# First attention of a small vision tower: the class row as column 129 of an image's second tile, values on two bank pairs, another order on ScalarE

### What does this kernel compute?

```python
qkv = x @ w_qkv                                  # 192 -> 3 * 12 * 64
dots = einsum('bhid,bhjd->bhij', q, k) * scale[None, :, None, None]
se = dots.mean(axis=1, keepdims=True)
dots = where(diag, -inf, dots)
_, idx = top_k(dots, int(n * 0.75))              # n = 257: 192 are kept
keep = zeros(...).at[bi, hi, ii, idx].set(True)
dots = where(keep, dots, -inf) + se
attn = softmax(dots, axis=-1)
out = einsum('bhij,bhjd->bhid', attn, v)
return out.transpose(0, 2, 1, 3).reshape(b, n, h * dh) @ w_out + b_out
```

### What does the change do?

The probabilities of the class row ride along with the second tile of their image. `PT` and `pcT` have 129 columns; on odd tiles ScalarE copies the class row's transposed probabilities into column 129, `attend` and `attend_class` work on 129 columns, and `output` copies 129 columns, so that `class_out` on TensorE and VectorE is dropped. `values` alternates between banks 6/7 and 4/5; the values of tiles 2 and 3 move behind `prepare(3)`. The class queries come before `prepare(2)`. On ScalarE the copy `negC` comes ahead of the exponentials of tile 0 and `queries(3)` among them; in search 3 the exponentials of tile 2 stand between the rounds, and part of tile 1 is taken out ahead of it. `class_mask` on VectorE follows `select(1)` and no longer `select(2)`. On GpSimd `logits(3)` follows `normalise(2)`. The projections of tiles 0 and 1 stand before `extract(2)`.

```diff
--- before.py
+++ after.py
-        PT = sb("PT", [P, 2, 4, P])
-        pcT = take(NC0, P)
+        PT = sb("PT", [P, 2, 4, P + 1])
+        pcT = take(NC0, P + 1)
         seb = sb("seb", [P, 2, NT])
         negC = take(NC0, NT)
         WC = take(NC0, NT)
         XC = take(NC0, NT)
-        Oc = take(P, B * C0, H)
...
@@ -576,11 +572,12 @@
             logits(1)
             for t in range(1, QT):
                 beyond(t - 1)
-                if t >= 2:
-                    logits(t)
+                if t == 2:
+                    logits(2)
                 if t + 1 < QT:
                     deviation(t + 1)
                 normalise(t - 1)
+            logits(3)
 
             pool.wait_ge(s_xz, 16)
             pool.wait_ge(s_pos, 1)
...
@@ -639,9 +636,10 @@
                     i.then_inc(s_kps, 1)
 
             def values(n, lhs, m):
+                at = 6 - 2 * (n % 2)
                 for half in range(2):
                     for k in range(KD):
-                        i = mm(bank[0:m, 6 + half, 0:IN0 // 2], lhs[:, k],
+                        i = mm(bank[0:m, at + half, 0:IN0 // 2], lhs[:, k],
                                wq0[:, k, 2 * IN0 + half * 384:2 * IN0 + half * 384 + 384], k == 0, k == KD - 1)
                 i.then_inc(s_vps, 1)
 
@@ -697,23 +695,25 @@
                 mm(bank[r, 4, 0:P], Ls[t % 2][:, :, NP], ident).then_inc(s_ptps, 1)
 
             def attend(t, c):
+                w = P + t % 2
                 pe.wait_ge(s_pt, t * (GR + 1) + c + 1)
                 if t and c == 0:
                     pe.wait_ge(s_ot, t)
                 for k in range(2):
                     for g in range(2):
                         hd = 2 * c + g
-                        i = mm(bank[HD0 * g:HD0 * (g + 1), 6 + c // 3, (c % 3) * P:(c % 3 + 1) * P],
-                               v0[:, 2 * (t // 2) + k, hd * HD0:(hd + 1) * HD0], PT[:, c % 2, 2 * g + k, :],
+                        i = mm(bank[HD0 * g:HD0 * (g + 1), 6 + c // 3, (c % 3) * w:(c % 3 + 1) * w],
+                               v0[:, 2 * (t // 2) + k, hd * HD0:(hd + 1) * HD0], PT[:, c % 2, 2 * g + k, 0:w],
                                c % 3 == 0 and k == 0, False, skip_group_check=True)
                 i.then_inc(s_av, 1)
 
             def attend_class(t):
+                w = P + t % 2
                 r = slice(ROW1 * (t // 2), ROW1 * (t // 2) + H)
                 pe.wait_ge(s_pt, (t + 1) * (GR + 1))
                 pe.wait_ge(s_vcb, 1)
                 for c in range(C0):
-                    i = mm(bank[:, 6 + c // 3, (c % 3) * P:(c % 3 + 1) * P], vcb[r, c * P:(c + 1) * P], pcT[r, :],
+                    i = mm(bank[:, 6 + c // 3, (c % 3) * w:(c % 3 + 1) * w], vcb[r, c * P:(c + 1) * P], pcT[r, 0:w],
                            False, c % 3 == 2, skip_group_check=True)
                 i.then_inc(s_otps, 1)
 
@@ -744,21 +744,12 @@
                 pe.wait_ge(s_nc, 1)
                 mm(bank[0:NC0, 6, 0:NT], mix, negC).then_inc(s_lc, 1)
 
-            def class_out():
+            def class_probs():
                 pe.wait_ge(s_pcn, 1)
                 for k in range(2):
                     i = nc.tensor.transpose(bank[:, 2, k * NC0:(k + 1) * NC0], XC[:, k * P:(k + 1) * P],
                                             ident[0:NC0, 0:NC0])
                 i.then_inc(s_pctps, 1)
-                pe.wait_ge(s_pct, 1)
-                for b in range(B):
-                    r = slice(ROW1 * b, ROW1 * b + H)
-                    for c in range(C0):
-                        o = bank[:, 1 + 2 * b, c * H:(c + 1) * H]
-                        for k in range(2):
-                            mm(o, v0[:, 2 * b + k, c * P:(c + 1) * P], PCT[:, k, r], k == 0, False)
-                        i = mm(o, vcb[r, c * P:(c + 1) * P], pcc[r, :], False, True)
-                i.then_inc(s_ocps, 1)
 
             def project(t):
                 for c in range(C0):
@@ -772,34 +763,35 @@
             pe.wait_ge(s_se, 2)
             keys(1)
             for v in range(2):
-                if v:
-                    pe.wait_ge(s_vev, v)
                 values(v, xT[:, :, cols(v)], P)
-            pe.wait_ge(s_vev, 2)
+            pe.wait_ge(s_vev, 1)
             values(2, xc0, NC0)
-            for v in range(2, 4):
-                pe.wait_ge(s_vev, v + 1)
-                values(v + 1, xT[:, :, cols(v)], P)
+            pe.wait_ge(s_vev, 3)
+            class_queries()
             pe.wait_ge(s_kev, 2 * C0)
             prepare(2)
-            pe.wait_ge(s_vev, 5)
-            class_queries()
             class_scores()
             prepare(3)
+            pe.wait_ge(s_qev, 4)
+            values(3, xT[:, :, cols(2)], P)
             pe.wait_ge(s_lc, 2)
+            values(4, xT[:, :, cols(3)], P)
+            pe.wait_ge(s_vev, 5)
             extract(0)
+            pe.wait_ge(s_se, 4)
+            class_probs()
             extract(1)
-            pe.wait_ge(s_se, 4)
-            class_out()
+            pe.wait_ge(s_ot, 2)
+            pe.wait_ge(s_pct, 1)
+            project(0)
+            project(1)
             extract(2)
             pe.wait_ge(s_ot, 3)
-            pe.wait_ge(s_otc, 1)
-            for t in range(3):
-                project(t)
+            project(2)
             extract(3)
             pe.wait_ge(s_ot, QT)
-            for t in range(3, TILES):
-                project(t)
+            project(3)
+            project(4)
 
...
@@ -1074,7 +1066,8 @@
 
             def values(n, out, p):
                 act.wait_ge(s_vps, n + 1)
-                copy(out.rearrange("p (a n) -> p a n", a=2), bank[0:p, 6:8, 0:384]).then_inc(s_vev, 1)
+                at = 6 - 2 * (n % 2)
+                copy(out.rearrange("p (a n) -> p a n", a=2), bank[0:p, at:at + 2, 0:384]).then_inc(s_vev, 1)
 
             def queries(t):
                 act.wait_ge(s_qps, t + 1)
@@ -1111,20 +1104,28 @@
                 act.wait_ge(s_ptps, t * (GR + 1) + c + 1)
                 if t or c >= 2:
                     act.wait_ge(s_av, t * GR + c - 1)
-                copy(PT[:, c % 2].rearrange("p a n -> p (a n)"), bank[:, 4 + c % 2, :]).then_inc(s_pt, 1)
+                i = copy(PT[:, c % 2, :, 0:P], bank[:, 4 + c % 2, :].rearrange("p (a n) -> p a n", a=4))
+                if t % 2:
+                    at = ROW1 * (t // 2) + 2 * c
+                    act.wait_ge(s_pct, 1)
+                    i = copy(PT[:, c % 2, :, P].rearrange("p (g k) -> p k g", g=2), PCT[:, :, at:at + 2])
+                i.then_inc(s_pt, 1)
 
             def turned_class(t):
                 r = slice(ROW1 * (t // 2), ROW1 * (t // 2) + H)
                 act.wait_ge(s_ptps, (t + 1) * (GR + 1))
                 if t:
                     act.wait_ge(s_otps, t)
-                copy(pcT[r, :], bank[r, 4, 0:P]).then_inc(s_pt, 1)
+                i = copy(pcT[r, 0:P], bank[r, 4, 0:P])
+                if t % 2:
+                    i = copy(pcT[r, P:P + 1], XC[r, NP:NT])
+                i.then_inc(s_pt, 1)
 
             def output(t):
                 act.wait_ge(s_otps, t + 1)
-                at = (t // 2) * NT + (t % 2) * P
-                copy(OT0[:, :, at:at + P].rearrange("p (a c) n -> p a c n", a=2),
-                     bank[:, 6:8, 0:3 * P].rearrange("p a (c n) -> p a c n", c=3)).then_inc(s_ot, 1)
+                at, w = (t // 2) * NT + (t % 2) * P, P + t % 2
+                copy(OT0[:, :, at:at + w].rearrange("p (a c) n -> p a c n", a=2),
+                     bank[:, 6:8, 0:3 * w].rearrange("p a (c n) -> p a c n", c=3)).then_inc(s_ot, 1)
 
             keys(0)
             queries(0)
@@ -1144,8 +1145,6 @@
             for v in range(2):
                 values(v, v0[:, v, :], P)
             values(2, vcb, NC0)
-            for v in range(2, 4):
-                values(v + 1, v0[:, v, :], P)
 
             count(1, 0)
             queries(2)
@@ -1156,34 +1155,53 @@
                 if r < 3:
                     pair(2, 2 * r)
             mean(2)
-            for hd in range(H):
+            act.wait_ge(s_ncps, 1)
+            copy(negC, bank[0:NC0, 7, 0:NT]).then_inc(s_nc, 1)
+            for hd in range(8):
+                exponentials(0, hd)
+            queries(3)
+            for hd in range(8, H):
                 exponentials(0, hd)
             count(1, NRND)
-            act.wait_ge(s_ncps, 1)
-            copy(negC, bank[0:NC0, 7, 0:NT]).then_inc(s_nc, 1)
             act.wait_ge(s_lc, 1)
             copy(XC, bank[0:NC0, 6, 0:NT]).then_inc(s_lc, 1)
-            queries(3)
             for c in range(GR):
                 pair(3, c)
             mean(3)
 
-            for t in range(2, QT):
-                count(t, 0)
-                for r in range(1, NRND):
-                    turned(t - 2, 2 * r - 2)
-                    turned(t - 2, 2 * r - 1)
-                    count(t, r)
-                turned_class(t - 2)
-                output(t - 2)
-                for hd in range(H):
-                    exponentials(t - 1, hd)
```

(66 more changed lines are left out.)

### What did one profiled run look like?

One profiled execution on the slowest core, in us unless ns is written; L12 is line 12 of the kernel. 1 busy time (PEld: TensorE's weight loads), 2 busy tenths in 40 slices (PEclk: granted clock), 3 DMA queues, 4 the chain that ended last, 5 costly groups with the idle time before them and its releaser, 6 DMA issues.

```text
span 813.2 us, 10685 instructions
## 1 busy us (share of the span) xinstructions
PE 550.0 (68%) x3692; PEld 421.8 (52%) x3692; DVE 310.9 (38%) x1105; ACT 222.2 (27%) x708; POOL 124.3 (15%) x157
## 2 busy tenths in 40 slices
PE   2968687514497862998899347979956755566545
PEld 1735355303386661898889335959944311133323
DVE  6288467998944242011111045643344300010001
ACT  1363655635613310333343121412223000000000
POOL 0041826764810004000000300000000000000000
PEclk9969978655556955899999757955555777877787
DMA  8300000010000196788998110000000499999993
GB/s 207 109 0 1 1 1 1 1 26 6 0 1 0 32 427 181 203 245 221 260 244 240 48 32 1 1 0 0 0 2 0 158 428 428 427 421 422 415 422 150
DMA packets 54522, 117.17 MB, mean 144 GB/s; under 512 B 7484, under 2 KB 36696, under 8 KB 50392
## 3 DMA queue, kind: packets, MB, share of 16 engines
q1 hardware_dynamic: 53592, 115.18, 40.5%
q0 software_dynamic: 896, 1.58, 0.6%
HBM read 111.04 MB, written 5.71 MB: 144 GB/s over the span
## 4 chain that ended last, share of the span: by engine, by line
PE 45%; DMA 20%; DVE 15%; ACT 8%; issue 5%; SPq 4%; POOL 2%; DVEq 0%; POOLq 0%; ACTq 0%
PE bank L602 40%; DMA arena<-in_fc 13%; DMA OT<-expert_rows 6%; ACT arena L1100 3%; PE bank L945 2%; DVE arena L1400 2%; ACT L L1107 1%; POOL expert_rows L589 1%; DVE arena L1476 1%; POOL L L595 1%; DVE L L1676 1%; PE bank L609 1%; PE bank L836 1%; SPq L518 1%; PE bank L690 1%
## 5 line engine op out<-in xcount | busy, mean ns | idle before, releaser
L602 PE MATMUL bank<-arena,L 128*32 128x192 f32 x768 | 50.8, 446 | 36.3 <-DMA arena<-in_fc 36.3
L602 PE MATMUL bank<-arena,v 128*32 128x384 f32 x384 | 44.9, 634 | 34.4 <-DMA arena<-in_fc 34.4
L1211 ACT ACTIVATE OT<-bank,b1c 128x128 f32<-128x128 f32 x138 | 40.6, 365 | 99.9 <-PE bank L602 99.9
L602 PEld LDWEIGHTS bank<-arena,L 128*32 128x32 f32 x768 | 31.6, 151 | 55.2 <-DMA arena<-in_fc 39.1
L602 PEld LDWEIGHTS bank<-arena,v 128*32 128x32 f32 x384 | 14.3, 139 | 65.4 <-DMA arena<-in_fc 38.6
L602 PE MATMUL bank<-arena,qf 64*128 64x257 f32 (+1 forms) x144 | 36.0, 503 | 15.0 <-ACT qf L1055 8.4
L602 PE MATMUL bank<-v,L 96*128 96x257 f32 x96 | 38.8, 552 | 8.9 <-DVE L L1676 8.9
L602 PE MATMUL bank<-xT,wq 96*128 96x128 f32 (+5 forms) x224 | 42.4, 352 | 1.3 <-ACT xT L1055 0.8
L1620 DVE COPY OT<-bank 96x256 f32<-96x256 f32 x23 | 9.7, 421 | 87.4 <-PE bank L836 87.4
L602 PEld LDWEIGHTS bank<-xT,wq 96*128 96x128 f32 (+1 forms) x224 | 36.9, 220 | 7.8 <-issue 2.4
L602 PE MATMUL bank<-PT,v 128*64 128x128 f32 x192 | 20.2, 344 | 30.7 <-ACT PT L1055 30.7
(11 more groups left out here) (316 smaller groups left out, 1107.7 us busy)
## 6 DMA issues: line engine op xcount, KB each, us to landing
arena<-in_fc SPq DMA_DIRECT2D x64, 1152.0 KB, 11.5
v<-in_w1e SPq DMA_DIRECT2D x12, 576.0 KB, 4.8
w2e<-in_w2e SPq DMA_DIRECT2D x12, 576.0 KB, 5.5
L<-in_w1e SPq DMA_DIRECT2D x11, 576.0 KB, 4.8
neg<-in_w2e SPq DMA_DIRECT2D x11, 576.0 KB, 5.9
expert_rows<-hb SPq DMA_DIRECT2D x1, 2208.0 KB, 13.1
OT<-expert_rows SPq DMA_DIRECT2D x23, 96.0 KB, 5.1
expert_out<-neg SPq DMA_DIRECT2D x23, 96.0 KB, 2.5
```

The costliest lines, as they stand in the source:

```text
L602: return nc.tensor.matmul(o, l, r, start=start, stop=stop, **kw)
L1211: nc.scalar.activation(hT[n % 2][:, m, :], bank[:, 2 * (n % 2) + m // 3, (m % 3) * P:(m % 3 + 1) * P], ACT.Gelu, bias=b1c[:, n, m:m + 1]). ...
```

### How long did it take before?

| | before |
|---|---|
| median of three runs | 817.64 us |
| profiled execution, own time | 815.07 us |
| its span in the trace | 813.2 us |
| busy in the span: PE / DVE / ACT / POOL | 550.0 / 310.9 / 222.2 / 124.3 us |
| share of the chain that ended last: PE / DMA / DVE / ACT | 45 / 20 / 15 / 8% |
| mean granted TensorE clock | 0.743 of full |

### Did it help?

Run time went down by 6.2%.

The changed kernel takes 769.37 us (median of five runs, 764.9 to 807.51) against 817.64 us; the ratio is 0.9384, with a 95% interval of 0.9347 to 0.942. In a second set it took 769.49 us against 814.9 us, a ratio of 0.9427 (0.938 to 0.9474). It is 48 us faster, where 31 us were forecast.

The account below looks back on a forecast made before the run. No single engine was taken as the bound: VectorE's chain of searches, with TensorE and ScalarE pieces, sets the first attention's end. 4 + 9 + 3 + 10 + 6 - 1 = 31 us, from 817.6 to 787 us; range 775 to 801.

Parts of the forecast that it names:

- Everything later follows it, so I count what its end moves.: Whole kernel: all stages follow the first attention, so only the shift of its end was counted, 31 us.
- Search 2 sooner by 4 us: Start of the first attention: most of search 1's gain is lost to exponentials waiting and the class mask; about 4 us remain.
- its first marks: GpSimd, start of the first attention: logits of tile 1 and first four marks can start only about 2 us sooner.
- The gain by the end of search 1: VectorE no longer waits for the class queries until 110.0 us, so search 1 ends some 12 us sooner.
- Another 9 us for the class mask: Middle of the first attention: without the class mask behind select 2, search 3 gains another 9 us.
- 3 us for search 3: With the exponentials of tile 2 inside its rounds, search 3 ends 3 us sooner still.
- About 10 of the 17.9 us of class products: End of the first attention: the class product goes; VectorE had some 7 us of work under it, so about 10 count.
- 6 us for two projections: End of the first attention: two of three projections (9.04 us together) move into search 3, saving 6 us.
- 1 us for the small copies: The 129th column costs some dozen small copies, 1 us lost.
- The sum: First attention's terms together: 4 + 9 + 3 + 10 + 6 - 1 = 31 us.

### Why was the forecast right on the first attention and too small on the whole?

The main cause of the measured 48 us is a shorter first attention, about 31 us, most of it because the class mask now comes ahead of search 2 and no class products stand at the end of search 3. It ends at 249.2 and not 281.5 us, and 1.4 us of that difference were there ahead of anything that was changed. Another 16 us come in the second attention, which the diff does not touch: in the trace of a quick execution of the changed kernel (765.14 us) it runs at a mean granted clock of 0.81 and not 0.64, in 66.7 us and not 82.7.

- **"Everything later follows it, so I count what its end moves."** This is the step that failed. It took the 532 us behind the first attention as fixed, where they are not. In six of nine executions of the changed kernel the total lay near 767 us, and the trace of one has 514 us there, 18 us less, 16 of them in the second attention. The range of 775 to 801 us was built on the same step and missed for it.
- **Search 2 sooner by 4 us.** It was 6.1 us, or 4.7 without the 1.4 us from ahead of the change. The reasons were those named: GpSimd's logits and marks held the start (its first marks came 3.6 us sooner, 2.2 without the same 1.4, against 2 forecast), ScalarE waited 5.2 us for the class scores, and the class mask, 8.6 us, now stands ahead of search 2. The gain by the end of search 1 was put too high, at 12 us: the selection behind it ended 10.4 us sooner (133.3 to 122.9 us), 9.0 without the 1.4.
- **Another 9 us for the class mask, 3 us for search 3.** It was 9.4 us between the starts of searches 2 and 3, and 2.2 us more by the end of the last selection (17.7 us sooner in all).
- **About 10 of the 17.9 us of class products.** It was 9.6 us: the last masking began 27.3 us sooner. VectorE had waited 10.91 us for these products. Two runs show why the full 17.9 us was the wrong price: with the products put back but the mask kept early, they ran inside search 3 and the end of the first attention moved by 1.1 us, of which 0.7 were there ahead of the edit; with the mask put back too, it moved by another 20.0 us, of which 3.5 were there ahead of it. The 16.5 us left are the 8.6 us of the mask and 7.4 us in which VectorE waited for the products. So it is the early class mask that frees this time; once it is early, the 129th column is worth about 0.4 us in these traces.
- **6 us for two projections, less 1 us for the small copies.** With the projections alone put back the stretch from the output of tile 2 to the end of the first attention grew by 4.6 us. In the change itself TensorE's piece went from 9.04 to 4.21 us and not to a third: the one projection left runs wholly at a granted clock of 0.50, while of the three of before the last two had mostly had more (5.1 us at 0.81 behind 4.1 us at 0.50).
- **The sum.** 32.3 us measured at the end of the first attention, 30.9 without the 1.4 us from ahead of the change, against 31 forecast. At like levels the totals say the same: the middle level went from about 817 to 786 us (31 us), the high one from about 836 to 807 (29 us), the low one from 796 (a single execution) to about 767 (29 us).

What the median has beyond that is the share of executions at each level: the changed kernel was at the low one in six of nine, the kernel before in one of 34. In ten traces of the two kernels and their variants, the second attention took 66.7 and 65.6 us at 0.81 and 0.82 in the two quickest executions (765.14 us, and 774.33 us with the 1.4 us of delay behind the first attention), and 82.7 to 86.3 us at 0.60 to 0.64 in the eight others. The rows below show one way in which the two orders part. In these two traces the first 30.8 us of the second attention are alike, and so is the change to the second image, with a wait of 4.46 us while VectorE prepares it. TensorE then resumes at half clock, 1.2 of 2.4 GHz, in both traces. In the trace before it stays there to the end, for 42.4 us in which it is busy for 42.26 us; in the changed kernel it is back at full clock 7.7 us after it resumed. Before (stretches of the second attention: the first image, the change to the second, the rest):

```profile
499.50:530.30 30.80, 30.67 (x194) 27.65 (x194) 17.75 (x30) 12.52 (x49) 0.00 (x0) 0.85 0.00 1
530.30:539.80 9.50, 4.05 (x21) 3.35 (x20) 4.86 (x8) 0.38 (x1) 0.00 (x0) 0.61 0.00 0
539.80:582.20 42.40, 42.26 (x153) 37.28 (x154) 15.60 (x25) 11.50 (x45) 0.00 (x0) 0.50 0.00 0
```

Changed, with the rest in two parts:

```profile
467.10:497.90 30.80, 30.67 (x194) 27.65 (x194) 17.75 (x30) 12.65 (x49) 0.00 (x0) 0.86 0.01 1
497.90:507.30 9.40, 4.00 (x19) 3.30 (x18) 4.87 (x8) 0.38 (x1) 0.00 (x0) 0.60 0.00 0
507.30:515.00 7.70, 7.51 (x21) 5.76 (x22) 2.78 (x5) 2.18 (x9) 0.00 (x0) 0.50 0.00 0
515.00:533.80 18.80, 18.80 (x133) 17.61 (x133) 12.29 (x21) 8.81 (x36) 0.00 (x0) 0.95 0.00 0
```

TensorE's busy time ahead of this parting is the same to 0.05 us (30.67 us in both, then 4.05 and 4.00), so what differs is not that stage's own work. It is not the only way: in the execution of 785.93 us of the changed kernel the first 30.8 us of the stage were themselves at 0.50 and held 109 matmul instructions, not 194. The Trainium skill, on its page "TensorE: Matmul & The Clock Gate", Part 1 ("The HAM clock gate"), says that the clock's monitor runs free, so that one kernel gets different numbers of slow matmuls by the phase in which the monitor stands when the kernel starts. The spread within each kernel here, 765 to 807 us for one and 796 to 842 us for the other, agrees with that; no run here shows the phase itself.

Why the changed kernel runs at the low level so much oftener is not settled. Its lighter TensorE load in the last search is not shown to be the cause: with 36 spare products there the low level was gone (787.6 to 807.8 us in six executions), but with a delay of 1.4 us behind the first attention and no TensorE work at all it was nearly gone too (one of six below 785 us, median 789.6). Both kernels ran on another chip than the second set of the changed kernel and not beside it, so the chip may have a part in that. In the second set itself, on one chip, three of four executions of the changed kernel were at the low level, none of four with the class products back, and one of four with the two projections back. A particular fit in time is a guess and not shown: shifting the kernel before by 0.6 and 1.4 us did not bring the low level to any of twelve executions. The low median was measured in two sets, but the 16 us are not owed to less work in that stage, and nothing here says that they outlast the next small edit.

### What carries over to other kernels?

A side product's price is its wait at the place where it stands: ask first whether its inputs can be had a stage sooner, and only then how to make it cheaper. Where a stage of TensorE lasts tens of microseconds, do not take the time behind an edit as fixed; compare the stages of the two traces by their granted clock, count how many executions lie at each level, and credit the edit with the difference at like levels. Before two traces are compared by the clock time of an event, look at a piece ahead of the edit: the same piece ended between 63.3 and 67.2 us in the ten traces here. An edit judged by its median alone could here have been called 17 us better than it is.

### What did the runs show of the hardware?

- Half clock can last through dense work: over 42.4 us with TensorE busy for 42.26 us the granted clock was 0.50, and the same instructions, with the same work ahead of them, were at 0.95 after 7.7 us in another trace.
- Executions of one kernel on one core came at levels about 20 us apart. The second attention, the same instructions in all ten traces, took 65.6 and 66.7 us in the traces of the two quickest executions (granted clock 0.82 and 0.81) and 82.7 to 86.3 us (0.60 to 0.64) in the others.
- The small class products (128 rows by 12 columns) took 17.9 us for 36, about 0.5 us each, at a granted clock of 0.50.
